# Causal scores from one combined matrix, the longest key from per-token lengths, the first projection ahead of the branch, six exponential buffers and new step orders

## The diff under test

The causal scores take the queries times a combined matrix Wq.T Wk (step `c_form`, made once on the device from the weights), against the transposed tokens themselves; the key projection `c_k` goes. A column for the key bias rides with the values in `c_v`; it is subtracted from the negated maximum and added back. The longest key comes from a maximum over the token lengths, a transpose and a maximum (`pre_long`) instead of a product by head. The dots of the hash are computed in a step of their own (`pre_dot`). The bound for the branch is summed from squared weights in another layout. The weights of the first projection are in the first small load, the selection matrices are loaded in two halves for two of four head groups, and the large loads are laid out anew. `pre_proj:0` runs ahead of the branch. `e_buf` has six buffers. All four order lists are new. `FILL` is unchanged.

```diff
-E_BUFS = 5
+E_BUFS = 6
...
+COMMON = [("pre_norm", 0), ("pre_norm", 1), ("pre_xn", 0), ("pre_turn", 0), ("pre_xn", 1), ("pre_proj", 0)]
...
 TENSOR_ORDER = """
-pre_norm:0 pre_norm:1 pre_xn:0 pre_turn:0 pre_xn:1 pre_turn:1 pre_proj:0 pre_proj:1 pre_sel:0 pre_sel:1 pre_sel:2
-pair:0.0 pair:0.1 pre_n2:0 pair:1.0 pair:1.1 pre_len:0 pre_v:0 fill:0 pair:2.0 fill:1 fill:2 pair:2.1 pre_turn:2 fill:3
-pair:3.0 pair:3.1 store:0 fill:4 pv:0.0 pair:4.0 pair:4.1 pv:0.1 pv:1.0 pair:5.0 pre_proj:2 pair:5.1 pv:1.1 pv:2.0
...
+pre_norm:0 pre_norm:1 pre_xn:0 pre_turn:0 pre_xn:1 pre_proj:0 pre_sel:0 pre_turn:1 c_form pre_proj:1 pair:0.0 pair:0.1
+pre_sel:1 pre_sel:2 pre_v:0 pair:1.0 pair:1.1 pre_n2:0 pre_turn:2 pair:2.0 pre_long:0 pair:2.1 pre_len:0 pair:3.0
+pre_v:1 store:0 pair:3.1 pre_proj:2 pair:4.0 pair:4.1 pv:0.0 pv:0.1 pair:5.0 pv:1.0 pair:5.1 pv:1.1 store:1 pair:6.0
...
                 elif name == "pre_n2":
 
                     b = step[1]
-                    by_head = free_bank(pe, plan, step, 1)
-                    keep_busy(step, by_head)
+                    to = free_bank(pe, plan, step)
+                    keep_busy(step, to)
                     pe.wait_ge(HA.sq_ready, pieces_through(b))
-                    nc.tensor.matmul(by_head[0:HEADS, 0:L], n2_of[:], qk_sq[:, b, :], start=True, stop=True).then_inc(HA.rows_summed, 1)
-                    to = free_bank(pe, plan, step)
                     for t in range(T):
                         last = nc.tensor.matmul(to[:, t * HEADS:(t + 1) * HEADS], qk_sq[:, b, t * P:(t + 1) * P], n2_of[:],
                                                 start=True, stop=True)
                     last.then_inc(HA.n2_summed, 1)
+                elif name == "pre_long":
+
+                    b = step[1]
+                    to = free_bank(pe, plan, step)
+                    pe.wait_ge(HA.token_max_ready, b + 1)
+                    nc.tensor.transpose(to[0:HEADS, 0:P], n2_longest[:, b, :], ident[:]).then_inc(HA.rows_summed, 1)
                 elif name == "pre_len":
...
+                elif name == "c_form":
+
+                    to = free_bank(pe, plan, step)
+                    pe.wait_ge(rest_loaded, 16)
+                    pe.wait_ge(bound_loaded, 16)
+                    nc.tensor.matmul(to[:, 0:VB], rest_in[:, WQB:WQB + P], rest_in[:, WKB:WKB + VB], start=True, stop=True)
+                    nc.tensor.matmul(to[:, VB:VB + 1], rest_in[:, WKB:WKB + P], bound_in[:, BQ:BQ + 1], start=True, stop=True)
+                    nc.tensor.matmul(to[:, VB + 1:VB + 2], bound_in[:, BQ:BQ + 1].broadcast_to((P, P)), bound_in[:, BK:BK + 1],
+                                     start=True, stop=True).then_inc(form_summed, 1)
+                elif name == "c_q":
                     u = plan.rest[step[1]]
                     to = free_bank(pe, plan, step)
+                    pe.wait_ge(form_ready, 1)
                     pe.wait_ge(CA.xT_ready, u.i + 1)
-                    weights, done = (WQB, CA.q_summed) if name == "c_q" else (WKB, CA.k_summed)
-                    nc.tensor.matmul(to[:, 0:u.width], rest_in[:, weights, :], xT_b[:, u.b, u.cols], start=True, stop=True).then_inc(done, 1)
+                    nc.tensor.matmul(to[:, 0:u.width], rest_in[:, FORM:FORM + P], xT_b[:, u.b, u.cols], start=True,
+                                     stop=True).then_inc(CA.q_summed, 1)
                 elif name == "c_v":
                     u = plan.rest[step[1]]
                     to = free_bank(pe, plan, step)
+                    pe.wait_ge(form_ready, 1)
                     pe.wait_ge(CA.xT_ready, u.i + 1)
                     for n, t in enumerate(u.ts):
-                        last = nc.tensor.matmul(to[:, n * P:(n + 1) * P], xT_b[:, u.b, t * P:(t + 1) * P], rest_in[:, WVB, :],
+                        last = nc.tensor.matmul(to[:, n * VB:(n + 1) * VB], xT_b[:, u.b, t * P:(t + 1) * P], rest_in[:, BKB:BKB + VB],
                                                 start=True, stop=True)
                     last.then_inc(CA.v_summed, 1)
...
-                    pe.wait_ge(CA.k_ready, u.i + 1)
                     if u.i == 0 and t == 0:
                         pe.wait_ge(causal_ready, 1)
...
                     nc.scalar.activation(prob[:, t, 0:(t + 1) * P], bank_of(plan, step)[:, 0:(t + 1) * P], ACT.Exp,
-                                         bias=neg_max[:, u.b, t:t + 1], accum_out=sums[:, u.b, t:t + 1]).then_inc(CA.exp_done, 1)
+                                         bias=exp_bias[:, u.b, t:t + 1], accum_out=sums[:, u.b, t:t + 1]).then_inc(CA.exp_done, 1)
...
 
-        def hash_bits(ch, b, n2_of_token, dot, k1, k0, done):
-
+        def hash_dots(ch, b, dot):
+
+            ad, e = key[:, b, 0], key[:, b, 4]
+            ch.inc(nc.vector.scalar_tensor_tensor(ad, dot, -1.0, dot, ALU.mult, ALU.max))
+            ch.inc(nc.vector.tensor_scalar(hq[:, b, 0], dot, 0.0, None, ALU.is_ge))
...
 
             work = [key[:, b, n] for n in range(8)]
-            ad, nk2, t1, t2, e, bb, a2, ab = work
+            _, nk2, t1, t2, e, bb, a2, ab = work
             rec = longest_rec[:, b:b + 1, :].broadcast_to((P, T, HEADS))
-            ch.inc(nc.vector.scalar_tensor_tensor(ad, dot, -1.0, dot, ALU.mult, ALU.max))
+            ch.sync_to("hash_cols")
+            ch.sync_to("dots", b)
+            ch.inc(nc.vector.scalar_tensor_tensor(nk2, n2_of_token, U_HASH ** 2, rec, ALU.mult, ALU.mult))
+            ch.inc(nc.vector.scalar_tensor_tensor(a2, e, -U_HASH ** 2, rec, ALU.mult, ALU.mult))
             ch.sync()
-            ch.inc(nc.vector.scalar_tensor_tensor(nk2, n2_of_token, U_HASH ** 2, rec, ALU.mult, ALU.mult))
...
+                elif name == "c_form":
+
+                    dve.wait_ge(form_summed, 1)
+                    ch.inc(nc.vector.tensor_scalar(form_bias[:], bank_of(plan, step)[:, VB:VB + 2], SCALE_B, None, ALU.mult))
+                    ch.mark("form_bias")
+                    ch.sync_to("form_bias")
+                    nc.vector.tensor_scalar(rest_in[:, FORM:FORM + VB], bank_of(plan, step)[:, 0:VB], SCALE_B, None,
+                                            ALU.mult).then_inc(form_ready, 1)
...
                 elif name == "pre_n2":
                     b = step[1]
+                    dve.wait_ge(HA.n2_summed, b + 1)
+                    at = bank_of(plan, step)[:, 0:T * HEADS]
+                    nc.vector.reduce_max(n2_longest[:, b, :], at.rearrange("p (t h) -> p h t", t=T), AX_X).then_inc(HA.token_max_ready, 1)
+                    nc.vector.tensor_copy(n2[:, b], at.rearrange("p (t h) -> p t h", t=T)).then_inc(HA.n2_read, 1)
+                elif name == "pre_long":
+                    b = step[1]
                     dve.wait_ge(HA.rows_summed, b + 1)
-                    ch.inc(nc.vector.reduce_max(head_longest[:, b, :], bank_of(plan, step, 1)[0:HEADS, 0:L], AX_X))
+                    ch.inc(nc.vector.reduce_max(head_longest[:, b, :], bank_of(plan, step)[0:HEADS, 0:P], AX_X))
                     ch.sync()
                     nc.vector.scalar_tensor_tensor(longest_diag[:, b, :], head_longest[:, b, :].broadcast_to((HEADS, HEADS)), NORM_MIN ** 2,
                                                    ident[0:HEADS, 0:HEADS], ALU.max, ALU.mult).then_inc(HA.diag_ready, 1)
-                    dve.wait_ge(HA.n2_summed, b + 1)
-                    at = bank_of(plan, step)[:, 0:T * HEADS]
...
-                    nc.vector.tensor_reduce(neg_max[:, u.b, t:t + 1], bank_of(plan, step)[:, 0:(t + 1) * P], AX_X, ALU.max,
-                                            negate=True).then_inc(CA.max_ready, 1)
+                    ch.inc(nc.vector.tensor_reduce(neg_max[:, u.b, t:t + 1], bank_of(plan, step)[:, 0:(t + 1) * P], AX_X, ALU.max,
+                                                   negate=True))
+                    dve.wait_ge(CA.bias_ready, u.i + 1)
+                    ch.sync()
+                    extra = key_bias[:, u.b, t:t + 1]
+                    nc.vector.scalar_tensor_tensor(exp_bias[:, u.b, t:t + 1], neg_max[:, u.b, t:t + 1], extra, extra, ALU.subtract,
+                                                   ALU.add).then_inc(CA.max_ready, 1)
...
             load_x(0)
-            sp.dma_start(bound_in[:], w_bound).then_inc(bound_loaded, 16)
+            sp.dma_start(weights_in[:, 0:BOUND_W], w_bound).then_inc(bound_loaded, 16)
+            load_select(0)
             load_x(1)
-            sp.dma_start(attn_in[:], w_attn).then_inc(attn_loaded, 16)
-            sp.dma_start(select_in[:], select).then_inc(select_loaded, 16)
+            load_select(1)
+            sp.dma_start(weights_in[:, BOUND_W:BOUND_W + ATTN_W], w_attn).then_inc(attn_loaded, 16)
             load_x(2)
             sp.dma_start(rest_in[:], w_rest).then_inc(rest_loaded, 16)
...
 
             act.wait_ge(bound_loaded, 16)
-            nc.scalar.activation(w_sq[:], bound_in[:, 0:P], ACT.Square, accum_out=bound_rows[:, 0:1])
```

(51 more changed lines are left out.)

203 lines of the change are left out of this document (113 added, 90 removed).

## The program it belongs to

```python
x = x + hash_attention(layernorm(x))        # 16 heads of 8, queries = keys
x = x + ffn(layernorm(x))
x = x + causal_attention(layernorm(x))
x = x + ffn(layernorm(x))

# hash_attention: mask from one hash bit per query, one per key, for each head
max_norm = max over the tokens of norm(qkh)
xk  = qkh * (0.75 / max(max_norm, 1e-12))
nk2 = sum(xk * xk)
hk  = concat([xk, 0.5 - nk2, 0.5 - nk2 * nk2]) @ hash_a >= 0
hq  = concat([qkh / norms, 0, 0]) @ hash_a >= 0
probs = softmax(qkh @ qkh.T / sqrt(8) + where(hq == hk, 0, -10000))

# causal_attention
Q, K, V = x @ Wq.T + bq, x @ Wk.T + bk, x @ Wv.T + bv
Z = softmax(where(causal, Q @ K.T / sqrt(128), -inf)) @ V

# ffn, with x_prev the token before
r = sigmoid((mu_r * x + (1 - mu_r) * x_prev) @ W_r.T)
k = square(relu((mu_k * x + (1 - mu_k) * x_prev) @ W_k.T))
out = r * (k @ W_v.T)
```

## Baseline

| what | before |
|---|---|
| median of 3 runs | 122.99 us (122.69 to 123.01) |
| the profiled execution's own time | 122.28 us |
| its span, slowest core | 120.5 us |
| spans of the 8 cores | 118.8 to 120.5 us |
| TensorE busy (matmuls) | 110.7 us, 92% |
| ScalarE busy | 88.6 us, 74% |
| VectorE busy | 79.3 us, 66% |
| GpSimd busy | 24.7 us, 20% |

### One profiled run, no edit

The page is one execution under the profiler, slowest core; times in us unless marked ns, Lnnn a source line. Parts: engine busy times, 40 slices in busy tenths (PEclk is TensorE's granted clock), DMA queues, the critical chain, the costliest instruction groups (busy, mean ns, idle before and its releaser), DMA issues.

```text
span 120.5 us, 3207 instructions; the slowest of 8 cores (118.8 to 120.5 us)
## 1 busy us (share of the span) xinstructions
PE 110.7 (92%) x1145; PEld 64.8 (54%) x1145; DVE 79.3 (66%) x306; ACT 88.6 (74%) x154; POOL 24.7 (20%) x39
## 2 busy tenths in 40 slices
PE   6759978899999999999999999999989999999980
PEld 2133463234535454573543445477568798689960
DVE  2465998602403387596649849649688999899880
ACT  4125889798997999998999799997426775574520
POOL 3244350500000002027000400400631107204300
PEclk9995999999999999999999999999999999999999
DMA  2982612302502221000000000000000000000131
GB/s 55 185 189 101 179 44 69 99 10 70 153 19 94 96 91 56 5 0 0 5 0 0 5 3 0 0 5 0 5 0 0 3 0 0 5 3 0 46 107 34
DMA packets 4770, 5.24 MB, mean 43 GB/s; under 512 B 400, under 2 KB 4240, under 8 KB 4752
## 3 DMA queue, kind: packets, MB, share of 16 engines
q1 hardware_dynamic: 4752, 5.01, 15.1%
HBM read 3.17 MB, written 1.84 MB: 42 GB/s over the span
## 4 chain that ended last, share of the span: by engine, by line
PE 67%; DVE 10%; ACT 8%; issue 6%; DMA 3%; POOL 2%; SPq 1%; DVEq 0%; ACTq 0%
PE banks L737 18%; PE banks L718 10%; ACT e_buf L914 6%; PE banks L834 4%; PE banks L801 3%; DMA x_all<-x 3%; PE banks L819 3%; PE banks L789 3%; DVE xn L567 3%; PE banks L659 2%; PE banks L635 2%; PE banks L750 2%; PE banks L826 2%; PE banks L681 2%; PE banks L678 2%
## 5 line engine op out<-in xcount | busy, mean ns | idle before, releaser
L914 ACT ACTIVATE e_buf<-banks 128x1024 f32<-128x1024 f32 x64 | 61.4, 1030 | 5.1 <-PE banks L718 4.8
L737 PE MATMUL banks<-e_buf,v_aug 128*32 128x256 f32 x512 | 33.4, 384 | 0.7 <-POOL v_aug L575 0.6
L560 POOL TENSOR_TENSOR rstd<-mean_var,minus_half 128x2 f32<-128x2 f32 (+2 forms) x18 | 12.3, 688 | 74.7 <-DVE mean_var L973 74.7
L737 PEld LDWEIGHTS banks<-e_buf,v_aug 128*32 128x32 f32 x512 | 13.8, 109 | 13.2 <-issue 6.0
L718 PE MATMUL banks<-q,k 32*128 32x256 f16 x256 | 19.4, 273 | 1.2 <-DVE q L1046 0.8
L718 PEld LDWEIGHTS banks<-q,k 32*128 32x128 f16 x256 | 6.2, 92 | 17.1 <-ACT e_buf L914 11.8
L1100 DVE COPY u_sb<-banks 128x512 f32<-128x512 f32 x8 | 5.5, 687 | 12.1 <-PE banks L737 12.1
L567 DVE TENSOR_SCALAR xn<-x_all,mean_var,rstd 128x128 f32<-128x128 f32 x32 | 11.2, 410 | 3.1 <-POOL rstd L560 2.8
L966 DVE BATCH_NORM_STATS2 stats<-x_all 128x6 f32<-128x128 f32 x32 | 7.7, 281 | 3.0 <-DMA x_all<-x 2.8
L635 PE MATMUL banks<-ident,xn 128*128 128x128 f32 x32 | 6.7, 287 | 1.1 <-DVE xn L567 1.0
L1113 DVE SCALAR_TENSOR_TENSOR w_sel<-banks,hq 128x16 f32<-128x16 f32 x16 | 2.0, 167 | 7.6 <-PE banks L750 7.6
(11 more groups left out here) (135 smaller groups left out, 185.8 us busy)
## 6 DMA issues: line engine op xcount, KB each, us to landing
halves_dram<-hi SPq DMA_DIRECT2D x6, 128.0 KB, 2.3
k<-halves_dram SPq DMA_DIRECT2D x6, 128.0 KB
q<-halves_dram SPq DMA_DIRECT2D x6, 128.0 KB
halves_dram<-lo SPq DMA_DIRECT2D x4, 128.0 KB, 2.5
rest_in<-w_rest SPq DMA_DIRECT2D x1, 448.0 KB, 7.3
out<-x_all SPq DMA_DIRECT2D x3, 128.0 KB, 1.9
attn_in<-w_attn SPq DMA_DIRECT2D x1, 277.0 KB, 5.7
x_all<-x SPq DMA_DIRECT2D x2, 128.0 KB, 3.4
```

Source lines behind the costliest of these rows:

```text
L560: nc.gpsimd.tensor_tensor(rstd[:, N.i, b, tiles], mean_var[:, N.i, b, tiles, 1], minus_half[:, 0:len(ts)], ALU.pow).then_inc(N.pow_ready, 1)
L737: last = nc.tensor.matmul(to[32 * h:32 * h + 32, at * u.width:(at + 1) * u.width], v_aug[:, u.b, kt, q * HQ + h, :], e_buf[:, n % E_BUFS, ...
L914: nc.scalar.activation(e_buf[:, n % E_BUFS, 2 * pair:2 * pair + 2, :], s_buf[pair], ACT.Exp, scale=SCALE_A / SPLIT ** 2).then_inc(HA.exp_d ...
```

## Timing with the edit

Run time went up by 1.2%.

| what | before | after |
|---|---|---|
| median | 123.0 us (122.69 to 123.19, 4 runs) | 124.52 us (124.19 to 126.14, 4 runs) |
| ratio, 95% interval | 1 | 1.0117 (1.0077 to 1.0157) |
| profiled execution, its own time | 122.28 us | 124.75 us |
| spans of its 8 cores | 118.8 to 120.5 us | 119.7 to 122.9 us |
| mean granted clock of TensorE by core | 0.984 to 1.000 | 0.944 to 0.996 |

The account below looks back on a forecast made before the run. TensorE and ScalarE were taken to share the limit. Savings of 2.3 (start and filled stall), 1.3 (end) and 0.3 (norm product) sum to 3.9, 3.7 kept: 122.99 - 3.7 = 119.3 us, 8 times in 10 between 117.4 and 121.8.

Parts of the forecast that it names:

- The first value product hardly moves: Start: the first value product, at 22.31 us behind the hash bits, hardly moves, its new chain being threaded between pairs.
- TensorE and ScalarE share the limit: Between 28 and 84 us: TensorE busy 55.07 of 56 us and ScalarE 51.88, so these two engines bound the kernel.
- The first exponential goes from 13.58 to 12 us: Start: scaled weights come with the small load instead of waiting 3.11 us; first exponential about 1.6 us sooner.
- Two more exponentials, values and a projection fill the stall, 2.3 us: Before the first value product: two more exponentials, second values and third projection fill former stall; 2.3 us, start included.
- The end gives 1.3 us: End: dropping the key projection saves up to 1.85 us, counted as about 1.3; VectorE's added and lost work is even.
- The norm product by head: Middle: leaving out this product adds a few tenths to the saving, 0.3 us in the sum.
- The way to a slower kernel: Start and tail: combined matrix waits longer, clock falls while idle, VectorE stretches the tail; 123.8 us, slower at 0.08.

## Looking back

### Why the prediction was wrong

The main cause of the slowdown (124.52 against 123.0 us, ratio 1.0117) is TensorE's clock, mostly in the first 28 us. The rearranged start leaves TensorE idle: on a core at full clock it works 2.70 of 4 us between 8 and 12 us, against 3.10 before. Behind these stretches the granted clock falls from 1.00 to 0.50, the lower level, 1.2 GHz, and the fp32 products of the values and of the third projection, 1.25 and 1.12 us at full clock, take 2.2 and 2.0. The mean clock went from 0.991 to 0.975, and the slowest of the eight cores, which sets the time, from 121.27 to 122.57 us. With products on zeros put where TensorE stood idle, and no real work changed, the mean clock was 0.998, the slowest core 120.90 us and the ratio 0.9966 (0.9919 to 1.0013).

The clock explains the slowdown, 1.5 us in the time. It does not explain the other 3.7 us of the 5.2 between the predicted 119.3 and 124.52: these were to be saved by moving and removing work, and at equal clock nothing is saved. At a clock of 0.99 or more a core takes 119.79 us before and 119.65 after, and 119.84 with the products on zeros. The step that failed here is that the first value product would hardly move: on core 4, at full clock in both kernels, it came at 24.2 instead of 21.2 us, and this used up what the stretch behind it gained.

The Trainium skill, page TensorE: Matmul & The Clock Gate, section on how HAM oscillation bites in real kernels, describes the effect: waits between groups of products let the clock fall back, and the next group starts at half rate. There the waits are for DMA and several times longer. The trace agrees on the effect: on the slowest core TensorE stood idle four times between 7.4 and 11.0 us, for 0.33 to 0.59 us each, and 1.15 us just ahead of them, and from 11 us on its products are granted half the clock. An idle stretch does not always bring a fall, as the core at full clock had four like them. The same page of the Trainium skill says that a third core of a die running dense products takes the whole die to 13/16 of the clock. In the profiled executions of both kernels every core but one ran the pair stage, from 34 to 84 us, at a granted clock of 1.00, and that one at 0.97 (it fell to half between 38 and 42 us), so they do not show it.

- "TensorE and ScalarE share the limit" in the pair stage held: putting 0.76 us of TensorE work and a wait of 1.00 us for a bank into it made that stage 1.5 us longer at full clock.
- "The first exponential goes from 13.58 to 12 us" failed. The 13.58 us were those of one core that had lost its clock; the eight cores before lay at 11.9 to 13.6 us, after at 11.6 to 14.3. The weights did arrive early. But in TensorE's new list the second transposes stand behind the first selection, which waits for VectorE's half of the first projection: on core 4 they run at 9.91 us instead of 7.04. In the new order their copy starts 3.4 us behind the first pair of transposes; in the kernel before it is 1.4 to 2.0 us, and with the old order of the start put back into the changed kernel 1.5 to 2.0 us. The combined matrix waits for its load until 10.8 us, 0.5 later than assumed. Taking the projection ahead of the branch was right by itself: behind the branch, the second projection came 0.7 us later at full clock.
- "The first value product hardly moves" failed: from 20.8-22.3 to 24.2-27.7 us. At full clock 1.5 us of this is a wait for rows fetched from memory, since scores that need them were put ahead; with these scores behind it, it came at 22.1 to 22.7 us.
- "Two more exponentials, values and a projection fill the stall, 2.3 us" was right in kind: the stretch from the first to the last value product fell from 64.4 to 61.6 us. But the 2.8 us were paid by the later start, so the last value product of core 4, at full clock in both kernels, stood at 85.8 us, against 85.6.
- "The end gives 1.3 us" was mis-sized. Taking the key projection out of the kernel before, and nothing else, gave 0.8 us at full clock (ratio 0.9895). From the last value product to the last write of the result it made the work 0.66 us shorter (30.45 to 29.79 us); in the changed kernel 0.41 us of it is left (30.04). The 0.25 us between them go against the count of the added VectorE operations as even: each new one behind a maximum takes 0.220 us, not 0.152, and stands between score and exponential, where ScalarE waits 1.8 us in two places, against 1.1 before; VectorE is busy 26.37 of 28.60 us, against 26.09. That this is all of the difference was not tested. The 0.41 us do not reach the time: behind the last write of the result the changed kernel's span goes on for 3.74 us instead of 3.39, and the whole stretch stays at 33.8. Its seven closing products on zeros (three before) end 0.77 us behind that write; before, TensorE's last product ended 0.09 us ahead of it. That they cost the time was not tested.
- The norm product by head, gone as well, was to add 0.3 us. No run changes it alone.
- The way to a slower kernel, a late combined matrix with a fall of the clock, named the right mechanism with a chance of 0.08, and 123.8 us was 0.7 too low. The wait for the combined matrix, 0.1 to 0.8 us over the eight cores, is one of the idle stretches and not the cause of them all: moving it into the pair stage gave 126.66 us, slower still, as it made TensorE wait there, and on five of eight cores the clock fell to half behind that wait, where it had been full.

Open stays what else in the start makes TensorE idle: with the whole old order of the early steps, the projection behind the branch and the combined matrix in the pair stage, the kernel took 128.3 us, and on five of eight cores the clock fell between 16 and 20 us, where the kernel before kept it. The sixth buffer, the new way to the longest key and the new loads were not changed alone either.

### What to carry to other kernels

Compare cores and kernels at equal clock first: the slowest core sets the time, and a row of one core that has lost its clock is no basis for a saving. A saving in front of a fixed stretch counts only if the step that opens the stretch comes no later. A new order of a start must be priced by the idle time that it leaves on TensorE as well as by its chain; where it leaves gaps, put dummy products into them, and only there, since a heavier set, five of them right ahead of the first value product, made a core at full clock 1.7 us longer (121.39 against 119.65). One-off work belongs into an idle start even if it seems in the way: in the saturated stage the same 0.8 us of work, with the wait for a bank, cost 1.5 us at full clock, and on most cores a fall of the clock on top.

### What was not expected of the hardware

- Cores with the same program and the same data sizes lose the clock differently in one execution: 0.944 to 0.996, with spans of 122.9 to 119.7 us.
- Products on zeros changed the mean clock from 0.975 to 0.998, where real work was left as it was. A heavier set brought all eight cores of the profiled execution to 0.996 or more, and their spans to 120.4 to 121.9 us.
- One wait of TensorE of 1.00 us in a stage where it is busy otherwise was followed by a granted clock of 0.50 on five of eight cores; the other three waited as long and kept 1.00.
- A one-column operation on VectorE with a per-partition scalar took 0.220 us, a reciprocal of the same shape 0.152 us.
